# A four-layer graph network: source lookups split between two passes, variances for the roots on ScalarE, eight head buffers, first fills of the last pass moved

### What does this kernel compute?

```python
x = _layernorm(x + _L0_gnn_ref(x, edge_index, edge_weight, node_lock, W, b))      # pruned messages, summed by dst
x = _layernorm(x + _L1_gnn_ref(x, edge_index, W0, att_src0, att_dst0, b0, ...))   # attention, 8 heads, self loops
x = _layernorm(x + _L2_gnn_ref(x, edge_attr_64, W, A, src, dst))                  # attention with edge features
x = _layernorm(x + _L3_gnn_ref(x, relvectors, w_ih, w_hh, b_ih, b_hh, src, dst, etype))  # GRU on summed messages
```

### What does the change do?

Of the 198 source lookups, 79 (`EARLY`) stay in `dense` and 119 are issued in `edge_sum`, spread over its tiles; `src3_i` for those columns is worked out near the end of that pass. The three steps that make `d_ve` are done by ScalarE, behind its Exp, in place of GpSimd. `hd` has eight buffers in place of four. The first eight buffers of the last pass (`o_xg`) are loaded and filled with the bias during `edge_inputs`, the fills on ScalarE, which has no other work there.

```diff
 # gnn
+        EARLY = NB * 2 // 5
+        x3_in, filled = queue_sems("x3_in"), es.enter_context(nc.semaphore("node_filled"))
+        def lookup(pool, n):
+
+            if n >= QUEUES:
+                pool.wait_ge(row_in[n % QUEUES], 16 * (n // QUEUES))
+            into, by, k = (ends2_i, ends_i, n) if n < CE else (src2_i, src_i, n - CE)
+            nc.gpsimd.nop(nofuse=True)
+            nc.gpsimd.indirect_dma_start(
+                out=into[:, k:k + 1], out_offset=None, in_=Z[:, :],
+                in_offset=bass.IndirectOffsetOnAxis(ap=by[:, k:k + 1], axis=0)).then_inc(row_in[n % QUEUES], 16)
...
 # Prune.vector: only the columns 0 to EARLY of src2_i and src3_i are worked out here
...
 # dense, VectorE
+            nc.vector.memset(small[:, 0:1], EPS).then_inc(ones_set, 1)
+            nc.vector.memset(small[:, 1:2], EPS * EPS).then_inc(ones_set, 1)
...
-                    dve.wait_ge(*RO.at(j, "e2"))
+                    dve.wait_ge(*RA.at(j, "e2"))
 # dense, GpSimd
-                while rows_done[0] < min(upto, 2 * NB + CE):
+                while rows_done[0] < min(upto, NB + CE + g["EARLY"]):
...
+                    g["lookup"](pool, n - NB)
...
-                if j := joint(now, 5):
-                    s = j.slot % 2
-                    for l in range(2):
-                        if end := last_of(j, l):
-                            pool.wait_ge(*V.at(end, f"ag{l}"))
-                    var = lambda l: mv[l][s][:, :, :, :].rearrange("p b g v -> p (b g) v")[:, :, 1]
-                    for k, (l, scale, shift) in enumerate(((0, 1.0, EPS), (1, 1.0, EPS), (1, 1.0 + EPS, EPS * EPS))):
-                        nc.gpsimd.tensor_scalar(ve[s][:, k, :, :].rearrange("p b g -> p (b g)"), var(l), scale, shift,
-                                                ALU.mult, ALU.add).then_inc(RO.sem, 1)
...
-                rows(-(-(2 * NB + CE) * (now.number + 1) // (PAIRS + 1)))
+                rows(-(-(NB + CE + g["EARLY"]) * (now.number + 1) // (PAIRS + 1)))
 # dense, ScalarE, behind the Exp of the turn
+                if j := joint(now, 5):
+                    s = j.slot % 2
+                    if j.fixed:
+                        for l in range(2):
+                            if end := last_of(j, l):
+                                act.wait_ge(*V.at(end, f"ag{l}"))
+                    else:
+                        act.wait_ge(*V.at(Item(RING, PAIRS + 1, j.round, j.slot * B - 7), "ag1"))
+                    if old := j.back(2):
+                        act.wait_ge(*RO.at(old, "c2"))
+                    var = lambda l: mv[l][s][:, :, :, :].rearrange("p b g v -> p (b g) v")[:, :, 1]
+                    for k, (l, scale, shift) in enumerate(((0, 1.0, 0), (1, 1.0, 0), (1, 1.0 + EPS, 1))):
+                        nc.scalar.activation(ve[s][:, k, :, :].rearrange("p b g -> p (b g)"), var(l), ACT.Identity,
+                                             bias=small[:, shift:shift + 1], scale=scale).then_inc(RA.sem, 1)
 # edge_sum
-        v, hd = tiles("v", [P, D], count=4), tiles("hd", [P, D], count=4)
+        v, hd = tiles("v", [P, D], count=4), tiles("hd", [P, D])
+        CE, EARLY = -(-NB // P), g["EARLY"]
+        later = lambda n: CE + EARLY + n * (NB - EARLY) // NB
...
+                        for n in range(later(i.number), later(i.number + 1)):
+                            g["lookup"](pool, n)
...
-                        if old := i.back(4):
+                        if old := i.back(RING):
                             act.wait_ge(h_out[old.slot], old.dma())
-                        nc.scalar.activation(hd[s % 4][:, :], pH[s % 2][:, 0:D], ACT.Copy).then_inc(A.sem, 1)
+                        nc.scalar.activation(hd[s][:, :], pH[s % 2][:, 0:D], ACT.Copy).then_inc(A.sem, 1)
...
+                    if now.number == NB + 6:
+                        rest = slice(EARLY, NB)
+                        for s in range(QUEUES):
+                            dve.wait_ge(g["row_in"][s], 16 * len(range(s, CE + NB, QUEUES)))
...
 # edge_inputs
+    xg = g["xg"] = [sb(f"o_xg{s}", [P, 2, 4 * D]) for s in range(RING)]
...
+                    if ROWS // 2 <= now.number < ROWS // 2 + RING:
+                        n = now.number - ROWS // 2
+                        a = g["X3"][n * 2 * P:(n + 1) * 2 * P, 0:D].rearrange("(p g) d -> p g d", g=2)
+                        sp.dma_start(xg[n][:, :, 0:D], a).then_inc(g["x3_in"][n], 16)
...
+            @block.scalar
+            def _(act):
+
+                for n in range(RING):
+                    nc.scalar.activation(xg[n][:, :, D:4 * D], g["gi_bias"][:, :].unsqueeze(1).to_broadcast([P, 2, 3 * D]),
+                                         ACT.Copy).then_inc(g["filled"], 1)
 # node_gru: the loads and fills of the first eight pairs fall away here
-                if i := now.back(0):
+                if (i := now.back(0)) and (old := i.back(RING)):
...
```

More of the change, by code:

```diff
@@ L395, in vector @@
         nc.vector.tensor_tensor(self.nk2[:, 0:1], g["colsq"][:, 0:1], g["colsq"][:, 1:2], ALU.add).then_inc(self.summed, 1)
-        nc.vector.tensor_scalar(self.second[:, :], g["src2_i"][:, :], 0.0, float(NB * P), ALU.is_gt, ALU.mult)
+        own = slice(0, g["EARLY"])
+        nc.vector.tensor_scalar(self.second[:, own], g["src2_i"][:, own], 0.0, float(NB * P), ALU.is_gt, ALU.mult)
         done(nc.vector.tensor_tensor(g["ends2_i"][:, :], g["ends_i"][:, :], g["ends2_i"][:, :], ALU.add))
-        done(nc.vector.tensor_tensor(g["src2_i"][:, :], g["src_i"][:, :], g["src2_i"][:, :], ALU.add))
-        nc.vector.tensor_tensor(g["src3_i"][:, :], g["src2_i"][:, :], self.second[:, :], ALU.add)
+        done(nc.vector.tensor_tensor(g["src2_i"][:, own], g["src_i"][:, own], g["src2_i"][:, own], ALU.add))
+        nc.vector.tensor_tensor(g["src3_i"][:, own], g["src2_i"][:, own], self.second[:, own], ALU.add)
         dve.wait_ge(self.w0_loaded, 16)
@@ L426, in dense @@
         RV = Steps(sm("dense_root_vec", c), "gs:0 n1:0 n2:0")
-        RO = Steps(sm("dense_root_pool", c), "e0:0 e1:0 e2:0 a1:0 a2:0 a3:0 a4:0 a5:0 a6:0 b1:0 b2:0 b3:0 b4:0 c1:0 c2:0")
+        RO = Steps(sm("dense_root_pool", c), "a1:0 a2:0 a3:0 a4:0 a5:0 a6:0 b1:0 b2:0 b3:0 b4:0 c1:0 c2:0")
+        RA = Steps(sm("dense_root_act", c), "e0:0 e1:0 e2:0")
         A = Steps(sm("dense_act", c), "ex:11 x1:8 x3:18 rh:18 x1T:9")
@@ L440, in dense @@
         y, w = (sb(f"d_{n}", [P, 3, B, 2], F32, c) for n in ("y", "w"))
+        small = sb("d_small", [P, 2], F32, c)
         diag = sb("d_diag", [P, KC, P], F32, c)
@@ L506, in _ @@
                     nc.vector.memset(mv[l][s][:, :, :, :], 1.0).then_inc(ones_set, 1)
-            dve.wait_ge(ones_set, 4)
+            nc.vector.memset(small[:, 0:1], EPS).then_inc(ones_set, 1)
+            nc.vector.memset(small[:, 1:2], EPS * EPS).then_inc(ones_set, 1)
+            dve.wait_ge(ones_set, 6)
             def stats(i, l, frm):
@@ L605, in rows @@
                         continue
-                    n -= NB
-                    if not n:
+                    if n == NB:
                         for s in range(QUEUES):
                             pool.wait_ge(row_put[s], 16 * len(range(s, NB, QUEUES)))
[L610 to L617, removed]
-            def turn(now):
-                if j := joint(now, 5):
-                    s = j.slot % 2
-                    for l in range(2):
-                        if end := last_of(j, l):
-                            pool.wait_ge(*V.at(end, f"ag{l}"))
-                    var = lambda l: mv[l][s][:, :, :, :].rearrange("p b g v -> p (b g) v")[:, :, 1]
-                    for k, (l, scale, shift) in enumerate(((0, 1.0, EPS), (1, 1.0, EPS), (1, 1.0 + EPS, EPS * EPS))):
-                        nc.gpsimd.tensor_scalar(ve[s][:, k, :, :].rearrange("p b g -> p (b g)"), var(l), scale, shift,
-                                                ALU.mult, ALU.add).then_inc(RO.sem, 1)
+                    g["lookup"](pool, n - NB)
+            def turn(now):
                 if j := joint(now, 5):
@@ L662, in turn @@
                     nc.gpsimd.tensor_tensor(ratio, one(w, 0), one(rs[s], 1), ALU.mult).then_inc(RO.sem, 1)
-                rows(-(-(2 * NB + CE) * (now.number + 1) // (PAIRS + 1)))
+                rows(-(-(NB + CE + g["EARLY"]) * (now.number + 1) // (PAIRS + 1)))
             turns.unrolled(turn)
             for s in range(QUEUES):
-                pool.wait_ge(row_in[s], 16 * len(range(s, NB + CE, QUEUES)))
+                pool.wait_ge(row_in[s], 16 * len(range(s, CE + g["EARLY"], QUEUES)))
         @block.scalar
@@ L681, in root @@
                 return Item(RING // B, NJ, i.round, (i.slot + d) // B)
+            act.wait_ge(ones_set, 6)
             def turn(now):
@@ L977, in edge_sum @@
         eps_set = sm("sum_eps_set", c)
+        second, rows_known = sb("sum_second", [P, NB], F32, c), sm("sum_rows_known", c)
         def tiles(n, shape, dt=F32, count=RING):
@@ L1025, in turn @@
                         sp.wait_ge(*A.at(i, "h"))
```

(41 more changed lines are left out.)

### Where does the old version spend its time?

One profiled execution on the slowest core, in us unless ns is written; L12 is line 12 of the kernel. 1 busy time (PEld: TensorE's weight loads), 2 busy tenths in 40 slices (PEclk: granted clock), 3 DMA queues, 4 the chain that ended last, 5 costly groups with the idle time before them and its releaser, 6 DMA issues. The chain is left out here.

```text
span 4532.0 us, 86398 instructions
## 1 busy us (share of the span) xinstructions
PE 4013.2 (89%) x18429; PEld 2745.9 (61%) x18429; DVE 3738.0 (82%) x12286; ACT 2678.3 (59%) x6395; POOL 2697.0 (60%) x3572
## 2 busy tenths in 40 slices
PE   6888788799888888888389997999989999999998
PEld 5777677577566666665155555666655555555554
DVE  6888888799666669999799996777758999999998
ACT  3777677789777756666345550000017777777776
POOL 6777777677544455554376646666635555555554
PEclk8899999899899999999699998999999999999999
DMA  6999555467799957777689977888855555555553
GB/s 144 181 183 193 177 180 186 164 198 208 234 286 284 286 170 218 220 216 211 159 237 261 252 197 210 239 240 239 240 180 158 163 159 163 159 163 161 162 161 121
DMA packets 739343, 902.23 MB, mean 199 GB/s; under 512 B 139399, under 2 KB 555142, under 8 KB 739052
## 3 DMA queue, kind: packets, MB, share of 16 engines
q1 hardware_dynamic: 612844, 661.10, 50.1%
q0 software_dynamic: 126208, 238.14, 20.5%
HBM read 633.79 MB, written 389.09 MB: 226 GB/s over the span
## 5 line engine op out<-in xcount | busy, mean ns | idle before, releaser
L2405 PE MATMUL o_pRZ<-whhT,o_x3T 128*128 128x512 f32 x1564 | 736.7, 593 | 0.0
L2370 ACT ACTIVATE o_xg<-gi_bias 128x1536 f32<-128x1536 f32 x196 | 287.5, 1468 | 627.8 <-PEq L190 627.8
L2322 POOL DMA_INDIRECT o_xg<-E,node_i x391 | 491.5, 1257 | 146.5 <-issue 107.7
L756 PE MATMUL d_pH<-W1x,d_x1T 128*128 128x256 f32 x1564 | 428.5, 406 | 0.0
L674 ACT ACTIVATE d_x<-d_v,d_nm,d_rs 128x256 f32<-128x256 f32 x782 | 404.7, 590 | 31.4 <-DVE d_nm L535 31.3
L2410 PE MATMUL o_pN<-whhT,o_x3T 128*128 128x256 f32 x1564 | 402.4, 380 | 0.0
L2405 PEld LDWEIGHTS o_pRZ<-whhT,o_x3T 128*128 128x128 f32 x1564 | 282.3, 191 | 197.8 <-issue 187.6
L2180 PE MATMUL gi_pRZ<-wihT,gi_aT 128*128 128x512 f32 x792 | 373.8, 594 | 0.0
L2410 PEld LDWEIGHTS o_pN<-whhT,o_x3T 128*128 128x128 f32 x1564 | 266.5, 190 | 149.7 <-issue 129.5
L1042 POOL DMA_INDIRECT sum_Xd<-in_x,dst_i x198 | 187.1, 945 | 228.3 <-DVE sum_st L1151 209.4
L756 PEld LDWEIGHTS d_pH<-W1x,d_x1T 128*128 128x128 f32 x1564 | 289.1, 206 | 53.0 <-issue 6.0
(11 more groups left out here) (399 smaller groups left out, 11638.8 us busy)
## 6 DMA issues: line engine op xcount, KB each, us to landing
E<-gi_gi SPq DMA_DIRECT2D x198, 384.0 KB, 3.6
X<-d_x SPq DMA_DIRECT2D x195, 260.0 KB, 3.5
d_x<-in_x SPq DMA_DIRECT2D x195, 256.0 KB
X<-d_x SPq DMA_DIRECT2D x195, 256.0 KB
o_xg<-X SPq DMA_DIRECT2D x195, 256.0 KB, 4.9
out<-o_out SPq DMA_DIRECT2D x195, 256.0 KB, 3.0
X<-heads_x SPq DMA_DIRECT2D x198, 130.0 KB
X<-att_x SPq DMA_DIRECT2D x198, 130.0 KB
```

Source lines behind the costliest of these rows:

```text
L756: last = nc.tensor.matmul(pH[i.slot % 2][0:R, j, :], lhs("x1T", i, j, k), g["W1x"][:, k, 0:D], start=False, stop=(k == KC - 1))
L2322: nc.gpsimd.indirect_dma_start(out=xg[i.slot][0:R, j, :], out_offset=None, in_=rows4[:, :], in_offset=bass.IndirectOffsetOnAxis(ap=g["node ...
L2370: nc.scalar.activation(xg[i.slot][0:R, 0:G, D:4 * D], g["gi_bias"][0:R, :].unsqueeze(1).to_broadcast([R, G, 3 * D]), ACT.Copy)\
L2405: nc.tensor.matmul(pRZ[2 * s + j][0:R, :], lhs(i, j, k), g["whhT"][:, k, 0:2 * D], start=(k == 0), stop=(k == KC - 1))
```

### What were the times without the change?

| | us |
|---|---|
| median of 3 runs | 4537.62 (4535.51 to 4543.35) |
| the profiled execution | 4533.82 |
| its span | 4532.0 |
| `dense`, first to last `d_ve` | 43.1 to 894.4 |
| `edge_sum`, first to last gather `sum_Xd` | 1178.6 to 1592.5 |
| `node_gru`, first fill of `o_xg` on ScalarE | 3361.6 |
| `node_gru`, first gather into `o_xg` | 3365.6 |

### Did it help?

Faster: a run takes 3.0% less time than it did.

| | before | after |
|---|---|---|
| median, us | 4540.28 (4 runs) | 4403.13 (4 runs) |
| ratio | | 0.9698, 95% interval 0.9681 to 0.9715 |
| span of the profiled execution, us | 4532.0 | 4403.7 |
| `dense`, first to last `d_ve`, us | 851.3 | 731.9 |
| first gather of the pass behind `dense`, at us | 909.6 | 784.1 |

What follows compares the result with a forecast made beforehand. The prediction took GpSimd to bound the dense pass, with VectorE the next limit. Gains of 105 us in dense, 0 in the sum pass and 4 in the last pass sum to 109 us, giving 4429 us, between 4385 and 4475.

Steps and rivals of the forecast that it cites:

- GpSimd holds the pass: Dense pass: GpSimd is full though not by busy time, 829 of some 855 us, and VectorE waits 134.9 us for its variances.
- 829 of 855 us: Dense pass: GpSimd's indirect transfers with the gap before each, 579 us, together with 52 root chains, 250 us.
- The 579 us of transfers: Dense pass: GpSimd's writes at 1.50 us each and lookups at 1.41 us each, gaps included.
- 105 us in dense: Dense pass: gain counted, of at most 135 us, as VectorE takes over with TensorE as close and ScalarE between VectorE turns.
- the 30 us kept back: Dense pass: why 105 us and not 135: TensorE at 66 to 68 of 80, ScalarE between two VectorE turns.
- 36 us for the variance steps: Dense pass: 52 variance steps of 0.7 us each taken off GpSimd.
- Both reliefs: Dense pass: 168 us of lookups and 36 us of variance steps off GpSimd, which drops to about 625 us.
- 0 us in the sum pass: Sum pass: no net gain, within 25 us either way; lookups' packets eat what eight buffers win at DMA share 0.93.
- GpSimd had room there: Sum pass: GpSimd, at 35 of 80 us, can take the moved lookups.
- 4 us at the start of the last pass: Last pass: it can gather as soon as it starts, not after a load and fill, 4 us gained.
- The way to slower: Sum pass lookups cost 1.0 us of DMA time each, ScalarE's variances come late in dense: 4622 us; slower given 0.03.

### Why was the prediction right, and where it was mis-sized?

Forecast 4429 us (4385 to 4475); measured 4403.13 us. The main cause: in the dense pass GpSimd, which issues 398 indirect transfers and refines the inverse roots, was full, and VectorE waited 134.9 us for it. Taking 119 lookups out ended that, and VectorE, 96% busy from 80 to 700 us, became the limit. This is shown by undoing the parts: with only ScalarE's variances undone, so that the lookups (with the eight head buffers and the early fills) carry the change, the kernel took 4405.41 us against 4539.85 before, 134 of the 137 us; with the lookups put back too, 4532.95 us.

- **GpSimd holds the pass: right, with two errors in the sum that nearly cancel.** It was argued from busy time plus the gap in front of each transfer, 829 of 855 us, although its busy share is only 75%. The 579 us of transfers in it hold 20.4 us in which GpSimd sat idle before its first write. The root chain with its variances was put too low, at 4.8 us; a cycle in the timeline shows 4.74 us of chain and 1.14 us of variances and hop, 5.9 us. Added up from the timeline, GpSimd is occupied for 856 of 871 us before the change and for 629 of 747 us after it.
- **105 us in dense: right in kind, too small.** The variances' stretch fell from 851.3 to 731.9 us, and the next pass starts 125.5 us earlier. The term that was wrong is the 30 us kept back from VectorE's 134.9 us of waiting for TensorE and for ScalarE as a new link. VectorE waits 3.5 us for ScalarE's variances, and it has 23 us of idle time left from 80 to 700 us. TensorE, 66 to 68 of 80 us busy in the windows before, was feared as a second limit and was none: it is 92% busy after the change. Part of its busy time before came from the clock: from 80 to 700 us it waited 85.1 us for VectorE at a granted clock of 0.93 of the 2.4 GHz level; after the change the clock was 0.99, and over the whole pass the 128x256 matmul's mean went from 406 to 381 ns.
- **36 us for the variance steps: too small alone, and nothing on top.** Both reliefs were booked on GpSimd, but one was enough. ScalarE's variances alone (with the eight head buffers and the early fills) gained 77 us, part of it because GpSimd's root chains ran in 216 us in place of 241; on top of the lookups they added 2 us, inside the spread. Once VectorE is full, further relief of GpSimd buys little: with the last 79 lookups gone from dense too, the stretch was 726.7 us against 731.9.
- **0 us in the sum pass: right (445.3 and 444.2 us), for half of the reason.** The 82.7 us wait for the head-row stores went, and a wait for the loads of destination columns took its place, 74.5 us in a window of 300 us, at an unchanged DMA share of 0.92; with four buffers the wait for the stores came back, 72.2 us, and the pass took 444.6 us. That DMA holds this pass is argued from the share and the unchanged pace, not shown. But the reading that GpSimd had room there, at 35 of 80 us busy, left out the 0.30 us before each issue. At 1.25 us an issue, 198 gathers and 119 lookups are 396 us of a stretch of 414: the split was nearly at its limit. With all 198 lookups there the pass took 515.3 us and the kernel 4479.08 us.
- **4 us at the start of the last pass: right.** From the first gather of the inputs pass to the last pass's first transposition it is 627.4 before and 624.4 us after (622.1 to 624.4 in all seven kernels with the early fills). The early fills and the eight buffers alone gave 6 us (ratio 0.9988, 0.9979 to 0.9998).
- **The way to slower: did not happen.** It feared lookups as dear in DMA time as the writes, and variances as late from ScalarE as from GpSimd. In the run with all lookups in the sum pass the DMA share fell to 0.83; the danger was GpSimd's issue rate. VectorE waited 3.5 us for ScalarE's variances.

A lookup's row on GpSimd is 0.94 us long, while its data landed a median of 3.2 us after issue, so the row doesn't hold the move. By "Perfetto Trace Analysis" of the Trainium skill, section "DMA Instruction — SWDGE (GPSIMD)", the reported end is when the last of GpSimd's processors has written its descriptors; the trace agrees in that the row ends before the data lands, and what fills the row no run here shows.

The medians differ by 137 us and the spans of the two profiled runs by 128 us, because the profiled run of the kernel before took 4533.82 us, 6.5 below its median, and that of the changed kernel 4405.58 us, 2.5 above. The passes between `dense` and the end hold no more than 3 us of the 128.

Open: where the 11 us of the kernel with four head buffers come from, and why GpSimd's small steps differ in length between kernels.

### What carries over to other kernels?

Count an engine that issues indirect transfers by its slots, not by its busy share: here 0.95 us and a gap of 0.30 us each, so that 75% busy was full and 35 of 80 with one gather a tile was over half. When two reliefs act on one limit, price the distance to the next engine's limit and not the sum of both; the smaller one may be worth nothing. When work moves to another pass, count what its issuing engine already has there: 119 lookups were free in the sum pass and 198 cost 71 us.

### What was not expected of the hardware?

- A read issued by GpSimd costs the same for 128 indices of 4 bytes (median 0.944 us) and of 1 KB rows (0.946 us). The last pass's indirect transfers, of 4 KB rows, have a median of 1.09 us. In the dense pass the mean was 1.05 to 1.06 us with single issues up to 1.41 us, in the sum pass never over 1.01 us. The Trainium skill, "SBUF — State Buffer", section "SBUF: two separate sides", says that GpSimd can't write descriptors while VectorE holds the port pair that they share. That could bring the longer issues, but VectorE's busy share alone doesn't: in the pass behind `dense` it was busy for all of 960 to 1100 us before the change, and the gathers there had a median of 0.946 us and at most 1.09 us. Whether certain VectorE instructions do, no run here isolates.
- While the 4-byte writes into `Z` run, other transfers take longer. Before the change, from 240 to 320 us (writes) and from 560 to 640 us (lookups) the hardware queue moved 14.5 and 14.2 MB, but its packets took 99.5% and 52.4% of the 16 engines' time and the 260 KB stores of `X` landed 7.3 and 3.0 us after issue. The packets of GpSimd's own queue took 1.9% and 1.1%. This didn't hold the pass: VectorE ran 213 and 219 instructions in the two windows.
- Small steps on GpSimd weren't of one length: the same product of 128x24 values took 0.71 us at 403 to 494 us of the kernel before and 0.24 us in half of the cases of the kernel with all lookups in dense and ScalarE's variances.
